# Attention inside a language-model block: exponentials added on GpSimd ahead of the ones matmul, value and ones matmuls side by side, score and maxima banks cut per head

## The diff under test

Steps 4 to 8 of a group are the five whose exponentials are 512 columns wide in the second half of the queries. For them the ones matmuls go: GpSimd adds the five tiles into `acc` in 8 additions of two heads each, and one set of four ones matmuls over `acc` adds the result to bank 5 at the next group's step 0. The other seven steps keep their ones matmuls, which now stand directly behind the value matmuls, with no piece of the maxima between them. A step's scores rotate head by head through three banks, each with an exponential of its own, and the maxima have three banks in place of two. `acc` lies where the cosine and sine tables lay, so these are loaded again for each sequence behind its attention. The order of GpSimd's other work in a group and the places of four ScalarE copies move.

```diff
@@ -54,6 +54,17 @@
 NPIECE = len(PIECES)
 USES = PIECES[:FIRST + 3] + [("T", 0)] + PIECES[FIRST + 3:] + [("T", 1)]
 NUSE = len(USES)
+LAST_BANK = 1
+
+
+def use_bank(k):
+
+    return M_BANKS[LAST_BANK if k == NUSE - 1 else k % 3]
+
+
+def use_free(k):
+
...
 
+ADDED = [4, 5, 6, 7, 8]
+NADD = 2 * (len(ADDED) - 1)
+SUM_FIRST, SUM_END = 9, NSTEP - 1
+NEXP = GQ * NSTEP
+
+
+def sums_of(m):
+
+    return m not in ADDED
+
+
+def pe_ns(n):
+
+    w = step_range(n)[1]
+    return (2 if sums_of(n % NSTEP) else 1) * w * 4 / 2.4
+
+
 def plan(first):
 
 
-    width = [step_range(n)[1] for n in range(NSTEP)]
     begin = 3 if first else 0
-    work = [[2 * width[n]] * 2 + [4 * width[m] for m in WEIGHTED[n] for _ in range(2)] +
-            [0 if WEIGHTED[n] else IDLE] for n in range(NSTEP)]
-    cost = [110 + (u[3] * u[5] if u[0] == "P" else 500) for u in USES]
+    work = [[step_range(n)[1] / 2.4 + 14] * GQ + [sum(pe_ns(m % NSTEP) for m in WEIGHTED[n]) + 300 if WEIGHTED[n] else IDLE]
+            for n in range(NSTEP)]
+    cost = [150 + (u[3] * u[5] if u[0] == "P" else 500) for u in USES]
     total, k, done, spent = sum(sum(x) for x in work[begin:]), 0, 0, 0
     result = []
     for n in range(NSTEP):
...
     return result
 
 
-IDLE = 1500
+IDLE = 600
 
...
 V_BANKS = [0, 1, 4, 5]
+S_BANKS = [0, 1, 2]
+M_BANKS = [3, 6, 7]
+P_BANKS = [0, 1, 2, 4]
 V_TURNS = {0: T - 2, 3: T - 1}
 
 
...
         raw = sb("raw", [P, 2, 1024])
-        cos_sb = sb("cos_sb", [P, S])
-        sin_sb = sb("sin_sb", [P, S])
+        trig = sb("trig", [P, 2, S])
         attn = sb("attn", [P, 2, H])
         r_hi = sb("r_hi", [P, 2, H], F32R)
         rden = sb("rden", [P, H // HD, HD])
@@ -167,6 +196,8 @@
         ps = ctx.enter_context(nc.psum_tensor("ps", [P, 8, 512], F32))
 
         r_lo = attn[:].bitcast(F32R)
+        cos_sb, sin_sb = trig[:, 0, :], trig[:, 1, :]
+        acc = trig[:].rearrange("p x (y n) -> p (x y) n", n=H)
 
         attn_flat = attn[:].rearrange("p u n -> p (u n)")
...
@@ -360,9 +395,9 @@
                     max_rows(gi + 1, 1 - u, 0)
                     if ahead:
 
-                        gate(st_ps, gi * NSTEP + 8)
+                        gate(st_ps, gi * NEXP + 8 * GQ)
                         load_group(b, g + 2, u, 0)
-                        gate(st_ps, gi * NSTEP + NSTEP)
+                        gate(st_ps, gi * NEXP + NEXP)
                         load_group(b, g + 2, u, 1)
                     max_rows(gi + 1, 1 - u, 1)
...
@@ -375,6 +410,8 @@
 
                 gate(o_ps, (b + 1) * (2 * NKV))
                 sp.dma_start(down_sb, down).then_inc(down_in, 16)
+                for dst, src in ((cos_sb, cos), (sin_sb, sin)):
+                    sp.dma_start(dst, src).then_inc(trig_in, 16)
                 with sp.Fori(0, 3) as n:
                     for u in range(2):
...
@@ -485,25 +523,44 @@
                 def values(g, u):
                     pool.tensor_copy(vg[:, u, :, :], v_all[:, :, bass.ds(g * HD, HD)]).then_inc(vg_set, 1)
 
+                def masked(gi, n):
+
+                    gate(e_set, gi * NEXP + GQ * n + GQ + 3)
+                    pool.affine_select(out=work[:, n % 3, :, 0:P], in_=work[:, n % 3, :, 0:P], compare_op=ALU.is_ge,
+                                       fill=0.0, base=0, pattern=[[0, GQ], [1, P]], channel_multiplier=-1).then_inc(e_mask, 1)
+
+                def added(gi, n, x):
+
+                    heads = slice(2 * x, 2 * x + 2)
+                    first = work[:, ADDED[0] % 3, heads, :] if n == ADDED[1] else acc[:, heads, :]
+                    gate(e_set, gi * NEXP + GQ * n + 2 * x + 2 + 3)
+                    if n != ADDED[1]:
+                        gate(a_set, gi * NADD + (n - ADDED[1] - 1) * 2 + x + 1)
+                    pool.tensor_tensor(acc[:, heads, :], first, work[:, n % 3, heads, :], ALU.add).then_inc(a_set, 1)
+
                 def group(g, u, first=False, last=False):
                     gi = b * NKV + g
-                    for n in range(NSTEP):
-                        if n in DIAG:
-
-                            gate(e_set, gi * NSTEP + n + 2)
-                            pool.affine_select(out=work[:, n % 3, :, 0:P], in_=work[:, n % 3, :, 0:P], compare_op=ALU.is_ge,
-                                               fill=0.0, base=0, pattern=[[0, GQ], [1, P]], channel_multiplier=-1).then_inc(e_mask, 1)
-                        if n == 4 and not first:
-                            split_attn(g - 1, 1)
-                        if n == 5 and not last:
-                            if not first:
-                                gate(o_ps, gi * 2)
-                            values(g + 1, 1 - u)
-                        if n == 7:
-                            split_attn(g, 0)
-                        if last and n in (5, 6):
-                            c = C_O + n - 5
-                            split_lo(b, c, n - 5, c % 2)
+                    for n in range(4):
+                        masked(gi, n)
+                        if last and n in (1, 2):
+                            c = C_O + n - 1
+                            split_lo(b, c, n - 1, c % 2)
+                    if not first:
+                        split_attn(g - 1, 1)
+                        gate(o_ps, gi * 2)
+                    if not last:
+                        values(g + 1, 1 - u)
+                    for n in (5, 6, 7):
+                        for x in range(2):
+                            added(gi, n, x)
+                    masked(gi, 8)
+                    masked(gi, 9)
+                    gate(e_mask, gi * len(DIAG) + DIAG.index(8) + 1)
+                    added(gi, 8, 0)
+                    masked(gi, 10)
+                    added(gi, 8, 1)
+                    masked(gi, 11)
+                    split_attn(g, 0)
 
                 def split_attn(g, qh):
...
@@ -638,15 +695,19 @@
                         w = step_range(n)[1]
                         if first and n == 2:
                             gate(p_lo, (b + 1) * (2 * MT) + 2)
-                        act.wait_ge(st_ps, gi * NSTEP + n + 1)
-                        act.activation(work[:, n % 3, :, 0:w], ps[:, 0:GQ, 0:w], ACT.Exp, scale=SCALE).then_inc(e_set, 1)
-                        if n == 2 and not first:
+                        for j in range(GQ):
+                            i = gi * NEXP + GQ * n + j
+                            if n >= 7 and j % 2 == 0:
+                                gate(a_set, gi * NADD + 2 * max(n - 8, 0) + j // 2 + 1)
+                            act.wait_ge(st_ps, i + 1)
+                            act.activation(work[:, n % 3, j, 0:w], ps[:, S_BANKS[(GQ * n + j) % 3], 0:w], ACT.Exp, scale=SCALE).then_inc(e_set, 1)
+                        if n == 3 and not first:
                             attn_hi(g - 1, 1)
-                        if n == 6:
+                        if n == 7:
                             attn_hi(g, 0)
-                        if last and n in (4, 5):
-
-                            split_hi(b, C_O // 2, n - 4, n - 4)
+                        if last and n in (1, 2):
+
+                            split_hi(b, C_O // 2, n - 1, n - 1)
 
                 def attn_hi(g, qh):
...
@@ -829,7 +890,7 @@
                     r = (b * MT + m) * 2 + hf
                     gate(p_lo, r + 1)
                     gate(p_ps, r + 1)
-                    bank = ps[:, 2 * u + hf, :]
+                    bank = ps[:, P_BANKS[2 * u + hf], :]
                     v.tensor_tensor(r_sin[:, hf, :], bank, sin_sb[:, H * hf:H * hf + H], ALU.mult).then_inc(p_sin, 1)
                     v.tensor_tensor(r_cos[:, hf, :], bank, cos_sb[:, H * hf:H * hf + H], ALU.mult).then_inc(p_cos, 1)
                     one()
...
@@ -845,7 +906,7 @@
                 def maximum(g, u, k):
 
                     gi = b * NKV + g
-                    bank = ps[:, 6 + k % 2, :]
+                    bank = ps[:, use_bank(k), :]
                     if USES[k][0] == "P":
                         _, qt, kh, w, j, heads = USES[k]
                         n = before(k)
@@ -854,7 +915,7 @@
                                         axis=AX_X, op=ALU.max).then_inc(mx_rd, 1)
                         if n in (FIRST - 1, NPIECE - 1):
                             x = int(n >= FIRST)
-                            gate(mx_rd, gi * NUSE + k + 3)
+                            gate(mx_rd, gi * NUSE + k + 1 + 3)
                             v.tensor_reduce(out=negm[:, u, x, :].rearrange("p (j t) -> p j t", j=GQ), in_=mx[:, u, :, 4 * x:4 * x + 4, :],
                                             axis=AX_X, op=ALU.max, negate=True).then_inc(m_neg, 1)
                     else:
...
@@ -1035,11 +1097,13 @@
 
                     r = (b * MT + m) * 2 + hf
                     pe.wait_ge(p_lo, r + 1)
+                    if u == 1 and hf == 1:
+                        pe.wait_ge(v_set, b * T + 7 + 4)
                     terms = [(l, rr) for k in range(KT) for l, rr in halves(
```

(119 more changed lines are left out.)

## What the kernel has to compute

```python
q = (x @ Wq.T).reshape(bsz, q_len, 32, 32).transpose(0, 2, 1, 3)
k = (x @ Wk.T).reshape(bsz, q_len, 8, 32).transpose(0, 2, 1, 3)
v = (x @ Wv.T).reshape(bsz, q_len, 8, 32).transpose(0, 2, 1, 3)
q = _apply_rope(q, cos, sin); k = _apply_rope(k, cos, sin)
k = jnp.repeat(k, 4, axis=1); v = jnp.repeat(v, 4, axis=1)
logits = jnp.einsum('bhqd,bhkd->bhqk', q, k) * scale
logits = jnp.where(causal, logits, jnp.finfo(logits.dtype).min)
attn = jax.nn.softmax(logits, axis=-1)
out = jnp.einsum('bhqk,bhkd->bhqd', attn, v)
h = h + out.reshape(bsz, q_len, 1024) @ Wo.T
```

## Baseline

| | |
|---|---|
| median of 3 runs | 3295.65 us |
| span of the profiled execution | 3291.2 us |
| PE (TensorE matmul) busy | 2934.4 us, 89% |
| DVE (VectorE) busy | 1651.8 us, 50% |
| ACT (ScalarE) busy | 1012.2 us, 31% |
| POOL (GpSimd) busy | 829.5 us, 25% |
| chain that ended last | PE 75%, DVE 9%, issue 6%, DMA 4%, ACT 3%, POOL 1% |

### One profiled run, no edit

How to read it: one execution, slowest core, us unless ns; L and a number is a source line. 1 busy time by engine, 2 the same in 40 slices (tenths; PEclk the granted TensorE clock), 3 DMA queues, 4 the chain that set the end, 5 groups by cost and what they waited for, 6 DMA issues and landing times.

```text
span 3291.2 us, 57978 instructions
## 1 busy us (share of the span) xinstructions
PE 2934.4 (89%) x19182; PEld 1991.7 (61%) x19182; DVE 1651.8 (50%) x3002; ACT 1012.2 (31%) x989; POOL 829.5 (25%) x770
## 2 busy tenths in 40 slices
PE   6998999988789999997988999999788889999978
PEld 5774445684776544467577644447658764444765
DVE  4465666241646666624164666561425556655142
ACT  2213333314211333431421234342242123434223
POOL 4321111315232111121523211113142321111314
PEclk9999999999998899998999999999899989999989
DMA  4242211136533112114644311111573432111157
GB/s 136 84 126 58 50 39 35 47 111 225 184 114 121 38 38 49 25 53 129 230 156 126 108 45 44 37 26 53 172 244 104 134 94 51 38 37 26 64 167 253
DMA packets 192950, 318.38 MB, mean 97 GB/s; under 512 B 18960, under 2 KB 102928, under 8 KB 192208
## 3 DMA queue, kind: packets, MB, share of 16 engines
q1 hardware_dynamic: 171408, 241.29, 24.9%
q0 software_dynamic: 21312, 74.20, 6.7%
HBM read 205.32 MB, written 110.10 MB: 96 GB/s over the span
## 4 chain that ended last, share of the span: by engine, by line
PE 75%; DVE 9%; issue 6%; DMA 4%; ACT 3%; POOL 1%; SPq 1%; DVEq 1%; POOLq 0%; ACTq 0%
PE ps L1121 17%; PE ps L1060 12%; PE ps L1168 11%; PE ps L1042 10%; PE ps L1101 9%; PE ps L1205 4%; PE ps L1215 4%; ACT work L642 3%; PE ps L1065 3%; PE ps L997 2%; PE ps L1028 2%; DVE mx L853 1%; DVE work L841 1%; PE ps L976 1%; DVE x_lo L794 1%
## 5 line engine op out<-in xcount | busy, mean ns | idle before, releaser
L853 DVE TENSOR_REDUCE mx<-ps 128x1 f32<-128x512 f32 (+3 forms) x1216 | 787.8, 661 | 593.8 <-PE ps L1065 428.0
L642 ACT ACTIVATE work<-ps 128x2048 f32<-128x2048 f32 (+3 forms) x384 | 557.1, 1451 | 931.2 <-PE ps L1101 931.2
L1060 PE MATMUL ps<-kst,ring 96*128 96x512 f32 (+3 forms) x1536 | 538.7, 397 | 29.4 <-DMA kst<-qk_dram 18.3
L1060 PEld LDWEIGHTS ps<-kst,ring 96*128 96x128 f32 x1536 | 277.3, 195 | 457.5 <-DVE mx L853 332.6
L1101 PE MATMUL ps<-ring,kst 98*128 98x512 f32 (+3 forms) x1536 | 416.2, 373 | 103.0 <-ACT work L642 93.7
L1042 PE MATMUL ps<-x_hi,ring 128*128 128x512 f32 x1280 | 410.6, 402 | 20.3 <-POOL attn L474 19.8
L494 POOL TENSOR_SCALAR_AFFINE_SELECT work<-work 128x512 f32<-128x512 f32 x256 | 162.7, 635 | 933.0 <-ACT work L642 933.0
L1168 PE MATMUL ps<-ring,x_hi 128*128 128x256 f32 x2048 | 374.3, 284 | 0.0
L1101 PEld LDWEIGHTS ps<-ring,kst 98*128 98x128 f32 x1536 | 258.0, 198 | 184.2 <-ACT work L642 135.4
L1121 PE MATMUL ps<-work,vg 128*32 128x512 f32 (+3 forms) x3072 | 350.0, 529 | 4.9 <-DVE attn L889 4.9
L1121 PE MATMUL ps<-work,ones 128*32 128x512 f32 (+3 forms) x3072 | 336.8, 511 | 0.0
(11 more groups left out here) (104 smaller groups left out, 3145.9 us busy)
## 6 DMA issues: line engine op xcount, KB each, us to landing
raw<-chunks_dram SPq DMA_DIRECT2D x118, 512.0 KB, 3.9
ring<-qk_dram SPq DMA_DIRECT2D x192, 256.0 KB, 4.2
qk_dram<-r_hi SPq DMA_DIRECT2D x80, 256.0 KB, 2.0
qk_dram<-attn SPq DMA_DIRECT2D x80, 256.0 KB, 2.6
y_dram<-x_hi SPq DMA_DIRECT2D x32, 512.0 KB, 3.3
y_dram<-x_lo SPq DMA_DIRECT2D x32, 512.0 KB, 4.6
x_hi<-z_dram SPq DMA_DIRECT2D x16, 1024.0 KB, 9.2
out_dram<-h SPq DMA_DIRECT2D x32, 512.0 KB, 6.9
```

What stands on the lines that cost most here:

```text
L642: act.activation(work[:, n % 3, :, 0:w], ps[:, 0:GQ, 0:w], ACT.Exp, scale=SCALE).then_inc(e_set, 1)
L853: v.tensor_reduce(out=mx[:, u, j:j + heads, qt, kh], in_=bank[:, 0:heads * w].rearrange("p (j n) -> p j n", j=heads), axis=AX_X, op=ALU.ma ...
L1060: last = mm_(bank[:, w * j:w * j + w], ring[0:96, 4 * u + j0 + j, P * qt:P * qt + P], kst[0:96, u, H * kh:H * kh + w], start=True, stop=True)
```

## Expected

TensorE was taken to set the pace of a 47.5 us group. Terms of -4.0 - 2.5 - 1.0 + 1.5 = -6.0 us a group, over 32 groups -192 us, gave 3105 us, between 3040 and 3200.

## On the chip

The kernel now needs 2.9% less time.

The changed kernel takes 3191.39 us (median of 4 runs, 3185.18 to 3199.25) where the kernel before takes 3292.15 us in the same comparison. The ratio is 0.9707, with a 95% interval of 0.9676 to 0.9737. It is faster by about 100 us, inside the predicted range of 3040 to 3200 us, but the gain is about half of the 192 us that the predicted 3105 us stood for.

The account below looks back on a forecast made before the run.

Parts of the forecast that it names:

- GpSimd's chain: Additions and masks in a row behind step 5, some 22 us against about 20 for steps 5 to 11: 1.5 us a group given back.
- What bounds it: In the attention TensorE sets the pace, busy 44.3 of 47.5 us a group, so TensorE time removed counts nearly in full.
- The missing sets: Five sets of four ones matmuls leave TensorE and one comes, at 1.0 us each: 4.0 us a group saved.
- The adjacency: Value and ones matmuls side by side save about ten changes of 32- and 128-column weights, 0.25 us each: 2.5 us a group.
- Exponentials by head: Let the scores start earlier: 1 us a group back of the 3.2 us in which PE stands idle.
- All 32 groups taken as alike: The sum of -6.0 us a group was applied to all 32 groups of the attention: -192 us.
- ScalarE near 25 us a group: Four exponentials of 0.60 us for one of 1.88 us put ScalarE near 25 us a group, still hidden.
- The strongest way to be slower: Additions 1.5 times as long beside VectorE's work: chain 32 us, group about 51 us, kernel about 3400 us; slower 0.05.

Follow-up runs that it names:

- the sets apart: Changed kernel without GpSimd's additions, all ones sets on TensorE, with one maxima piece put between a value set and its ones set: 3303.1 us, ratio 1.0043 to the kernel before.
- narrow additions: Changed kernel with the six additions of steps 6, 7 and 8 cut to 32 of 512 columns a head, sums incomplete: 3113.29 us, ratio 0.9468 to the kernel before.
- nothing added: Changed kernel without GpSimd's additions, all twelve ones sets on TensorE, adjacent to the value sets: 3205.25 us, ratio 0.9734 to the kernel before.

## Looking back

### Why the prediction had the direction right and the size twice too large

The kernel went from 3292 to 3191 us; 3105 was forecast. The main cause of the measured gain is the rearrangement of TensorE's work: with all ones matmuls kept on TensorE and only the adjacent value and ones sets, the exponentials by head, the three score and three maxima banks and the new places of the maxima pieces, the kernel takes 3205 us, some 88 us of the 100. GpSimd's additions, which the prediction expected to bring the most, bring about 14 us more, and the intervals of the two kernels overlap. Most of what the additions save is given back: with those of steps 6, 7 and 8 cut to 32 of 512 columns, which leaves the softmax sums incomplete and everything else as it is, the kernel takes 3113 us. That difference of 78 us is the price of GpSimd's chain, the row of additions and masks that each wait for the one ahead.

Point by point, in microseconds of a group of 12 steps. "Undisturbed" is a group in which the granted clock stays at full speed.

- **What bounds it: right.** TensorE was said to set the pace. It is busy 41.2 of 44.4 us after the change, and an undisturbed group shortens by what is taken from it: 0.87 us for each set of four ones matmuls.
- **The missing sets, 4.0 forecast: 3.5 measured.** Four sets were counted at 1.0 us, the hold of a set between 128-column matmuls. This counted the change of weights twice, since the adjacency had its own term. The adjacent set costs 0.87 us.
- **The adjacency, 2.5 forecast: under-sized.** With one maxima piece put back between value and ones sets, the kernel with all sets on TensorE goes from 3205 to 3303 us, 3.1 us a group, and 4.4 us in undisturbed groups, 0.37 us for each of twelve further visits to the 32-column weights where 0.25 was estimated. This compares two orders of one kernel. The kernel with exponentials by head alone, which has four score banks and two maxima banks, gets slower with adjacent sets (3253 to 3321 us): there TensorE waits up to 1.5 us for VectorE to free a bank, and its clock falls. The Trainium skill, in "TensorEngine Tiling (Array Packing)", section "Key Properties", says that changing the tiling mode drains TensorE; the trace agrees in that the first of two adjacent 512-column sets holds TensorE 0.88 us and a set before 128-column matmuls 1.00 us.
- **Exponentials by head, 1.0 forecast: right in size, mostly by luck.** Alone they make the kernel before take 3253 us, 1.0 us a group less. They do take away a wait of TensorE for ScalarE, of up to 1.3 us. But other waits take its place: an undisturbed group stays at 47 us, with 2.7 us of idle time where it was 2.9. The gain is a granted clock of 1.00 in a stretch of five groups where it was 0.98, and the forecast didn't speak of the clock.
- **Left out of the sum:** between the kernel with exponentials by head alone and the one with three score banks, the new places of the maxima and the sets apart lie some 45 to 50 us, 1.4 us a group by the ratios, or 2.2 us in an undisturbed group. The prediction put this at nothing. The traces point at the missing fourth score bank: with three banks TensorE's weight loads for the scores wait for ScalarE 60 times in five groups, 23.5 us in all, and with four banks and exponentials by head not once. But no run changed the banks alone, so bank and places aren't separated.
- **GpSimd's chain, 1.5 forecast: under-sized.** Its length was near what was forecast: an addition takes 2.37 us where 2.5 was said, and the chain lasts 20.5 us where 22 was said. Its price is 2.9 us between a group with narrow additions (41.5 us) and one with full ones (44.4 us). About 1.4 us of it is the wait: in step 11 TensorE idles for a score bank that ScalarE can't free, as forecast in kind and size. The other 1.4 us is the clock: behind that wait and a wait of 1.3 us for VectorE, which follows it and stands in the group with narrow additions too, the granted clock averages 0.67 where it is 1.00 with narrow additions, and the value and ones sets of step 11 take 2.7 us where they take 1.4 us. The prediction counted the wait and not the clock.
- **All 32 groups taken as alike: wrong.** A sequence's last group has no maxima of a next group to hide the chain: from its first exponential to its last that of the first sequence takes 38.6 us, against 31.9 with narrow additions, 35.0 with nothing added and 32.9 in the kernel before. Against the sets that they replace, the additions lose 3.6 us there outright.
- **ScalarE near 25 us a group: 21 measured,** and hidden as forecast, since four exponentials behind each other take 2.06 us and not four times 0.60.
- **The strongest way to be slower did not come about:** it needed additions 1.5 times as long beside VectorE's work, and they were not slowed.

From the times of the whole kernels, shared over 32 groups, in which groups with and without a falling clock are mixed, the steps are: exponentials by head -1.0, new banks and places +1.4, adjacency -3.1, missing sets -2.9, GpSimd's chain +2.4, together -3.2 where -3.1 was measured. The gains come to 7.0 us, near the 7.5 forecast. The costs come to 3.8 us where 1.5 was forecast: that is where the size went wrong, about 1.4 us for the banks and places that the sum left out and 0.9 us for the chain.

What remains open is when the clock falls. With one tile fewer on GpSimd and the maxima in place, the wait for GpSimd in step 11 is gone and undisturbed groups fall to 42.5 us, but the clock falls in other groups, the longest of which takes 47.2 us, and the kernel takes 3186 us, no different from the changed one within its interval. In the 47.2 us group the clock falls behind a 1.36 us wait of TensorE for VectorE at the end of step 11: the last maxima piece and the transpose that needs it stand next to each other there. A kernel with these two apart was not tried.

The Trainium skill, in "TensorE: Matmul & The Clock Gate", section "A second HAM failure mode: psum-queue depth-cycling", tells of a kernel whose TensorE idles shortly between groups of matmuls while it cycles through PSUM banks, and whose clock swings between its two levels. The traces here agree: in every fall that was looked at, the clock fell behind an idle time of 1.1 to 1.4 us. Such an idle time isn't enough by itself, though: in the kernel before, a wait of 1.30 us was followed by full speed in one group and by the lower clock in the next.

### What to carry to other kernels

When work leaves a bound engine for an idle one, don't compare the idle engine's busy time with the stage: follow its chain from the first input to the last consumer, in the groups that have the least other work too, and ask which buffer it keeps. Count a switch between matmul shapes once, either in the matmuls or in the switch, and check in the trace that the order which saves it brings no new wait; here adjacent sets were worth 98 us in the kernel with three maxima banks and cost 68 us in another order with two. Banks that a change takes from one use for another need a term in the sum. And an idle microsecond of TensorE costs more than itself when the clock falls behind it (here 1.4 us of wait brought 1.4 us of slower matmuls), so read the granted clock of each stretch before and after, not the busy share alone.

### What the runs showed of the hardware

- The clock falls in some groups and not in others of the same instructions. With narrow additions, groups of one kernel take 41.5, 43.3 and 46.5 us; the same wait of 1.35 us stands at the end of step 11 in a group of 41.5 us, with a clock of 1.00 behind it, and in one of 43.3 us, with a mean clock of 0.50 between 0.6 and 2.6 us behind it. So a kernel's undisturbed group and its mean are different numbers, and a saving can shorten the one and not the other.
- GpSimd's addition of two inputs of 1,024 elements takes 2373 ns in the chain, where VectorE is busy about two thirds of the time beside it, and 2383 ns in the weight preparation, where VectorE is busy over 90% of the time: how busy VectorE is makes no difference between these two. Beside an idle VectorE it wasn't measured.
- An exponential of 512 columns takes 0.60 us by itself, but four behind each other take 2.06 us, 0.52 us each, not the 2.4 us that the prediction added up.
